# Eight-expert block on eight cores: experts in whole sequences, merged row maxima, smaller weight loads, a shorter last sum

### What is the reference?

```python
x = x + attn(layernorm(x))      # attn: layernorm, 16 heads of 8, causal softmax, wo, plus its own input
x = x + ffn(layernorm(x))
# ffn: 8 experts, hidden 512
gate = x @ W_gate
kth  = top_k(gate, 2)[0][..., -1:]
mask = softmax(where(gate >= kth, gate, -inf))
h = relu(einsum('bsd,edh->bseh', x, W1) + b1)
y = einsum('bseh,ehd->bsed', h, W2) + b2
out = (y * mask[..., None]).mean(axis=-2)
```

### Which lines change?

Four experts instead of five run in token halves; experts 4, 5 and 6 run over 512 tokens. In stages 1 to 3 the row maxima of four heads are three matmuls of 512 columns instead of eight of 128 and 256, while VectorE reduces each head as before. The weights come as sixteen loads of 256 KB into four buffers instead of eight of 512 KB into two; the bytes and the memory stay the same. The last share (second half of expert 7) is no longer added into `y_sum` by VectorE: matmuls with the identity add `y_sum` and the masked share in PSUM while turning them, and the second half's output is stored as two pieces of one tile each, one from ScalarE's queue. All the tables of order are replaced.

```diff
-EARLY = 5
+EARLY = 4
-WRAW = 2
+WRAW = 4
-    return [[(0, 0), (1, P)]] if half == 0 else [[(2, 0)], [(3, 0)]]
+MERGED = [1, 2, 3]
+def max_parts(s, h, u):
+    if STAGES[s][0] == 1:
+        return [(2 + u, [h], 0)]
+    if s in MERGED:
+        return [(0, [0, 1, 2, 3], 0)] if h == 0 else [(1, [2 * h - 2, 2 * h - 1], 0)]
+    return [(0, [h], 0), (1, [h], P)]
...
-                        last = t.matmul(bank_of(step)[:, at:at + w], q1[:, g, i * P:(i + 1) * P], kz[:, g, h, 0:w], start=True, stop=True)
+                        last = t.matmul(bank_of(step)[:, at:at + len(heads) * w].rearrange("p (h k) -> p h k", k=w),
+                                        q1[:, g, i * P:(i + 1) * P], kz[:, g, heads[0]:heads[-1] + 1, 0:w], start=True, stop=True)
...
-        w_raw = sb("w_raw", [P, WRAW, 2 * H])
+        w_raw = sb("w_raw", [P, WRAW, H])
...
-                    sp.wait_ge(w_lo_ready, 2 * (at - WRAW + 1))
+                    sp.wait_ge(w_lo_ready, at - WRAW + 1)
-                    sp.dma_start(w_raw[:, at % WRAW, :].rearrange("p (e h) -> p e h", e=2), w1_t[:, e:e + 2, :]).then_inc(w_loaded[n], 16)
+                    sp.dma_start(w_raw[:, at % WRAW, :], w1_t[:, e, :]).then_inc(w_loaded[at], 16)
...
+                    if n == len(SUMS) - 1:
+                        dve.wait_ge(y_ready, n)
+                        for i in range(2):
+                            part = slice(first + i * P, first + i * P + P)
+                            v.scalar_tensor_tensor(out=masked[:, part], in0=sum_banks[n % 2][:, i * P:i * P + P],
+                                                   scalar=b_t[:, E * C + e:E * C + e + 1], in1=mb[e][:, first // HALF, i * P:i * P + P], op0=ALU.add,
+                                                   op1=ALU.mult).then_inc(masked_ready, 1)
+                        return
...
+                elif k == "OA":
+                    pe.wait_ge(y_ready, len(SUMS) - 1)
+                    for tile in (2, 3):
+                        out_bank_free(pe, tile)
+                        t.matmul(out_banks[tile], y_sum[:, tile * P:(tile + 1) * P], ident[:, :], start=True, stop=False)
+                elif k == "OB":
+                    tile = step[1]
+                    pe.wait_ge(*last_masked(tile))
+                    t.matmul(out_banks[tile], masked[:, tile * P:(tile + 1) * P], ident[:, :], start=False, stop=True).then_inc(out_filled, 1)
...
+                elif k == "OB":
+                    tile = step[1]
+                    dve.wait_ge(out_filled, tile - 1)
+                    v.tensor_tensor(ob[:, tile, :], out_banks[tile], x1[:, tile, :], ALU.add).then_inc(ob_ready, 1)
...
+            sp.wait_ge(ob_ready, 1)
+            sp.dma_start(out_t[:, 0:2, :], ob[:, 0:2, :]).then_inc(out_stored, 16)
+            sp.wait_ge(ob_ready, 3)
+            sp.dma_start(out_t[:, 3, :], ob[:, 3, :]).then_inc(out_stored, 16)
+            sp.wait_ge(out_stored, 48)
```

More of the change, by code:

```diff
@@ L95, in mx @@
     t, h = divmod(m, HG)
-    return [("MX", t, h, u) for u in range(len(max_units(STAGES[t][0])))] if t <= LAST else []
+    if t > LAST or (t in MERGED and h == HG - 1):
+        return []
+    return [("MX", t, h, u) for u in range(1 + STAGES[t][0])]
 def direct(step):
@@ L169 @@
[L169 to L172, removed]
+    ('QS', 2, 0, 256): -0.6845,
+    ('ST', 0, 0, 0): -0.6322,
+    ('ST', 0, 1, 0): 1.6423,
+    ('YT', 1): 1.6936,
+    ('MX', 1, 2, 0): 1.6958,
+    ('KS', 3, 0, 256): 1.6964,
+    ('ST', 0, 2, 0): 1.6969,
+    ('MX', 1, 3, 0): 1.7023,
+    ('KP', 1): 2.0521,
+    ('ST', 0, 3, 0): 2.474,
+    ('MX', 2, 0, 0): 2.7279,
+    ('NMT', 1): 3.5299,
+    ('QP', 1): 3.8312,
+    ('VP', 0): 4.4793,
@@ L173 @@
+    ('MX', 2, 1, 0): 5.1273,
+    ('ST', 1, 0, 0): 5.1278,
+    ('KS', 0, 256, 256): 5.128,
+    ('MX', 2, 2, 0): 5.1296,
+    ('QS', 0, 256, 256): 5.1296,
+    ('QS', 3, 0, 256): 5.1296,
+    ('ST', 1, 1, 0): 5.1296,
+    ('ST', 1, 2, 0): 5.1297,
+    ('ST', 1, 3, 0): 6.5594,
+    ('MX', 2, 3, 0): 6.5797,
     ('PV', 0, 1): 7.05,
-    ('MX', 3, 0, 0): 7.6752,
-    ('ST', 1, 3, 0): 7.6757,
-    ('NMT', 2): 7.6761,
+    ('MX', 3, 0, 0): 7.2063,
+    ('NMT', 2): 7.3626,
+    ('KS', 1, 256, 256): 7.627,
@@ L241 @@
[L241 to L255, removed]
+    ('ST', 2, 3, 0): 11.5198,
+    ('MX', 4, 0, 1): 11.7978,
@@ new lines @@
+    ('NMT', 3): 12.0757,
+    ('KS', 2, 256, 256): 12.3511,
+    ('MX', 4, 1, 0): 13.0233,
+    ('MX', 4, 1, 1): 13.6954,
+    ('ST', 3, 0, 0): 14.0517,
+    ('ST', 3, 1, 0): 14.2744,
+    ('MX', 4, 2, 0): 14.3895,
+    ('MX', 4, 2, 1): 14.5046,
+    ('QS', 1, 256, 256): 14.5214,
+    ('ST', 3, 2, 0): 14.5275,
+    ('QS', 2, 256, 256): 14.528,
+    ('MX', 4, 3, 0): 14.5285,
+    ('MX', 4, 3, 1): 14.5296,
+    ('PV', 2, 0): 14.5296,
+    ('PV', 2, 1): 14.5296,
+    ('MX', 5, 0, 0): 14.5429,
+    ('ST', 3, 3, 0): 14.9949,
@@ new lines @@
+    ('MX', 5, 0, 1): 15.0548,
+    ('MX', 5, 1, 0): 15.4435,
+    ('NMT', 4): 15.548,
+    ('B1T',): 15.6524,
+    ('MX', 5, 1, 1): 15.8308,
+    ('ST', 4, 0, 0): 15.948,
+    ('MX', 5, 2, 0): 15.974,
+    ('ST', 4, 0, 1): 16.0,
+    ('KS', 3, 256, 256): 16.3708,
+    ('MX', 5, 2, 1): 16.4771,
+    ('ST', 4, 1, 0): 16.7492,
+    ('MX', 5, 3, 0): 16.8172,
+    ('ST', 4, 1, 1): 16.8512,
+    ('NT', 1): 16.8852,
+    ('MX', 5, 3, 1): 18.5131,
+    ('QS', 3, 256, 256): 18.5311,
+    ('ST', 4, 2, 0): 18.5491,
@@ new lines @@
+    ('MX', 6, 0, 0): 18.554,
+    ('ST', 4, 2, 1): 18.5552,
+    ('PV', 3, 0): 18.5558,
+    ('ST', 4, 3, 0): 18.5559,
+    ('NMT', 5): 18.6116,
+    ('MX', 6, 0, 1): 18.6195,
+    ('MX', 6, 1, 0): 18.6274,
+    ('ST', 4, 3, 1): 18.6288,
+    ('PV', 3, 1): 18.6302,
+    ('MX', 6, 1, 1): 19.4385,
+    ('ST', 5, 0, 0): 20.2468,
+    ('NT', 2): 20.4949,
+    ('MX', 6, 2, 0): 20.743,
+    ('ST', 5, 0, 1): 20.7464,
+    ('MX', 6, 2, 1): 20.7498,
+    ('ST', 5, 1, 0): 21.6067,
+    ('MX', 6, 3, 0): 21.6206,
@@ L256 @@
+    ('NT', 3): 21.7297,
+    ('MX', 6, 3, 1): 21.8389,
+    ('ST', 5, 1, 1): 22.0942,
+    ('MX', 7, 0, 0): 22.2828,
+    ('ST', 5, 2, 0): 22.3664,
+    ('PV', 4, 0): 22.4499,
+    ('PV', 4, 1): 22.4658,
+    ('PV', 4, 2): 22.5828,
+    ('MX', 7, 0, 1): 22.6998,
+    ('NMT', 6): 22.787,
+    ('MX', 7, 1, 0): 22.8742,
+    ('ST', 5, 2, 1): 22.9729,
+    ('ST', 5, 3, 0): 23.1408,
+    ('MX', 7, 1, 1): 23.2637,
     ('PV', 4, 3): 23.6852,
+    ('ST', 5, 3, 1): 23.8051,
     ('MX', 7, 2, 0): 23.9251,
-    ('ST', 6, 0, 0): 24.1651,
@@ L259 @@
[L259 to L265, removed]
+    ('AT', 0): 23.9551,
+    ('MX', 7, 2, 1): 24.0202,
+    ('ST', 6, 0, 0): 24.0853,
+    ('ST', 6, 0, 1): 24.7236,
+    ('MX', 7, 3, 0): 24.9524,
+    ('WO', 0): 26.1848,
+    ('MX', 7, 3, 1): 26.229,
+    ('ST', 6, 1, 0): 26.2732,
     ('ST', 6, 1, 1): 26.45,
-    ('NT', 4): 26.5148,
+    ('PV', 5, 0): 26.5361,
@@ L274 @@
     ('PV', 5, 3): 28.2,
[L275 to L283, removed]
+    ('ST', 6, 3, 1): 28.5276,
+    ('ST', 7, 0, 0): 28.9578,
+    ('GT', 0): 29.0421,
+    ('L1', 0): 29.1264,
+    ('ST', 7, 0, 1): 29.7755,
+    ('L1', 1): 29.7912,
+    ('ST', 7, 1, 0): 29.8068,
+    ('NT', 5): 29.8381,
+    ('L1', 2): 29.8694,
+    ('ST', 7, 1, 1): 30.011,
+    ('L1', 3): 30.0417,
     ('ST', 7, 2, 0): 30.4102,
@@ L301 @@
[L301 to L307, removed]
+    ('NT', 6): 31.907,
+    ('L1', 6): 31.968,
+    ('PV', 7, 0): 31.9985,
+    ('MKT', 0): 32.115,
+    ('PV', 7, 1): 32.1175,
+    ('PV', 7, 2): 32.120000000000005,
+    ('PV', 7, 3): 32.1556,
+    ('L1', 7): 32.1761,
+    ('L1', 8): 32.1864,
+    ('L1', 9): 32.5564,
+    ('NT', 7): 32.5564,
+    ('L1', 10): 32.5565,
+    ('L1', 11): 32.6758,
@@ L393 @@
[L393 to L400, removed]
+    ('L1', 16): 42.9288,
+    ('L2', 13): 44.7477,
+    ('L1', 17): 44.941,
+    ('L1', 18): 45.1343,
+    ('L2', 14): 45.5209,
+    ('L2', 15): 47.0673,
+    ('L1', 19): 47.3549,
+    ('MKT', 1): 47.434,
+    ('L1', 20): 47.5131,
+    ('L1', 21): 49.698,
+    ('L1', 22): 50.416,
@@ new lines @@
+    ('L1', 23): 50.7434,
+    ('L2', 16): 51.5797,
+    ('L1', 24): 52.0469,
+    ('L1', 25): 52.5141,
+    ('L1', 26): 52.7856,
+    ('L2', 17): 53.1637,
+    ('L1', 27): 53.5417,
+    ('L2', 18): 54.3392,
+    ('L1', 28): 54.8825,
+    ('L1', 29): 56.4677,
+    ('L2', 19): 56.8266,
+    ('L1', 30): 57.1855,
+    ('L2', 20): 57.9033,
+    ('L1', 31): 58.557,
+    ('L1', 32): 58.5575,
+    ('L2', 21): 58.5575,
+    ('L2', 22): 58.5575,
+    ('L1', 33): 58.5576,
+    ('L2', 23): 59.6828,
+    ('L2', 24): 60.808,
@@ new lines @@
+    ('L2', 25): 62.2365,
+    ('L1', 34): 62.7011,
+    ('L1', 35): 63.0109,
+    ('L2', 26): 63.3293,
+    ('L2', 27): 63.6477,
+    ('L1', 36): 64.2845,
+    ('L1', 37): 64.3885,
+    ('L2', 28): 64.645,
+    ('L2', 29): 65.087,
+    ('L2', 30): 65.1427,
+    ('L1', 38): 65.1705,
+    ('L1', 39): 65.1983,
+    ('L1', 40): 65.3469,
+    ('L1', 41): 66.3774,
+    ('L1', 42): 68.4194,
+    ('L2', 31): 69.0024,
+    ('L1', 43): 69.5855,
+    ('L1', 44): 69.935,
+    ('L2', 32): 70.2846,
```

(300 more changed lines are left out.)

528 lines of the change are left out of this document (125 added, 403 removed).

### What does the profiler show before the change?

How to read it: one execution, slowest core, us unless ns; L and a number is a source line. 1 busy time by engine, 2 the same in 40 slices (tenths; PEclk the granted TensorE clock), 3 DMA queues, 4 the chain that set the end, 5 groups by cost and what they waited for, 6 DMA issues and landing times.

```text
span 117.4 us, 2774 instructions; the slowest of 8 cores (115.9 to 117.4 us)
## 1 busy us (share of the span) xinstructions
PE 106.7 (91%) x853; PEld 91.2 (78%) x853; DVE 94.6 (81%) x299; ACT 78.0 (66%) x186; POOL 88.9 (76%) x115
## 2 busy tenths in 40 slices
PE   4978998999999999988999997996999999699970
PEld 4966888897787868756775887986999988688960
DVE  5589987869989897972998959899779957976981
ACT  2315768884999698669654787945999499846000
POOL 7299957789897848634988595576999999999700
PEclk9999999999999999999999999999999999999998
DMA  1760010117536150600245083000071000000003
GB/s 52 144 171 0 0 48 14 37 45 200 168 91 185 42 178 0 174 10 0 38 157 168 3 207 156 0 0 0 13 290 68 0 0 6 0 0 0 0 0 89
DMA packets 8893, 8.07 MB, mean 69 GB/s; under 512 B 1144, under 2 KB 7344, under 8 KB 8880
## 3 DMA queue, kind: packets, MB, share of 16 engines
q1 hardware_dynamic: 8448, 7.71, 22.7%
q10 hardware_dynamic: 432, 0.20, 0.6%
HBM read 6.84 MB, written 0.28 MB: 61 GB/s over the span
## 4 chain that ended last, share of the span: by engine, by line
PE 65%; DVE 10%; ACT 8%; issue 7%; DMA 5%; POOL 3%; DVEq 0%; POOLq 0%; ACTq 0%
PE shared L1536 9%; PE st_ps L1561 7%; PE pv_ps L1578 7%; PE st_ps L1486 6%; DMA w_raw<-in_w_dram 5%; PE shared L1629 3%; PE st_ps L1647 3%; PE shared L1631 3%; PE shared L1630 3%; PE st_ps L1650 2%; PE st_ps L1648 2%; POOL w_lo L1146 2%; PE shared L1503 2%; ACT p L1263 2%; PE pv_ps L1650 2%
## 5 line engine op out<-in xcount | busy, mean ns | idle before, releaser
L1346 DVE CUSTOM_DVE_ANT_0 junk<-shared,mask 128x128 f32<-128x128 f32 (+1 forms) x64 | 28.4, 487 | 3.6 <-issue 1.6
L1221 ACT ACTIVATE p<-st_ps 128x384 f32<-128x384 f32 (+1 forms) x48 | 24.2, 529 | 7.0 <-PE st_ps L1561 7.0
L1146 POOL TENSOR_TENSOR w_lo<-w_raw,w_hi 128x512 fp32r<-128x512 f32 x16 | 20.9, 1310 | 2.6 <-ACT w_hi L1233 1.7
L1140 POOL TENSOR_SCALAR_AFFINE_SELECT p<-p 128x256 f32<-128x256 f32 x32 | 12.8, 419 | 8.5 <-ACT p L1221 8.5
L1536 PE MATMUL shared<-kz,q 128*128 128x128 f32 (+1 forms) x64 | 18.6, 361 | 0.6 <-ACT q L1206 0.5
L1561 PE MATMUL st_ps<-q,kz 128*128 128x256 f32 x96 | 17.5, 283 | 0.8 <-ACT p L1221 0.8
L1039 POOL TENSOR_TENSOR kz<-p,kz 128x256 fp32r<-128x256 f32 (+1 forms) x15 | 14.3, 970 | 4.0 <-DVE p L1439 3.2
L1561 PEld LDWEIGHTS st_ps<-q,kz 128*128 128x128 f32 x96 | 14.7, 189 | 3.3 <-ACT p L1221 1.4
L1629 PE MATMUL shared<-x,w_lo 128*128 128x256 f32 (+1 forms) x44 | 13.6, 310 | 1.1 <-DVE p L1439 1.1
L1630 PE MATMUL shared<-x,w_hi 128*128 128x256 f32 (+1 forms) x44 | 13.0, 295 | 0.0
L1631 PE MATMUL shared<-x,w_hi 128*128 128x256 f32 (+1 forms) x44 | 13.0, 294 | 0.0
(11 more groups left out here) (143 smaller groups left out, 300.2 us busy)
## 6 DMA issues: line engine op xcount, KB each, us to landing
w_raw<-in_w_dram SPq DMA_DIRECT2D x8, 512.0 KB, 5.0
p<-masks SPq DMA_DIRECT2D x2, 768.0 KB, 5.5
kz<-x SPq DMA_DIRECT2D x24, 32.0 KB, 2.2
junk<-masks SPq DMA_DIRECT2D x2, 256.0 KB, 3.7
early<-in_x_dram SPq DMA_DIRECT2D x2, 128.0 KB, 3.8
out_dram<-xr SPq DMA_DIRECT2D x2, 128.0 KB, 1.8
wqkv_s<-in_wqkv_dram ACTq DMA_DIRECT2D x1, 192.0 KB, 3.3
wo_s<-in_wo_dram SPq DMA_DIRECT2D x1, 64.0 KB, 3.2
```

The source lines that it names most:

```text
L1140: g.affine_select(out=v, in_=v, compare_op=ALU.is_ge, fill=0.0, base=0, pattern=[[0, 2], [1, P]], channel_multiplier=-1).then_inc(p_masked, 1)
L1146: g.tensor_tensor(w_lo[:, n, part], w_raw[:, at % WRAW, part], w_hi[:, n, part].bitcast(F32), ALU.subtract).then_inc(w_lo_ready, 1)
L1221: a.activation(p[:, s % 2, h, 4 * u:4 * u + w // P, :].rearrange("p b q -> p (b q)"), st_ps[:, n % 2, 0:w], ACT.Exp, scale=scale).then_inc ...
L1346: last = v.tensor_tensor_reduce(out=junk[:, n % 2, at:at + w], in0=bank_of(step)[:, at:at + w], in1=mask[:, S - w:S], op0=ALU.add, op1=ALU ...
```

### What were the times without the change?

| what | before |
|---|---|
| time, median of 3 | 119.14 us (119.12 to 119.23) |
| profiled execution | 119.1 us, span 117.4 us on the slowest core |
| spans of the 8 cores | 115.9 to 117.4 us |
| granted TensorE clock, means by core | 0.995 to 1.000 |
| busy of the span | PE 91%, DVE 81%, POOL 76%, ACT 66% |
| chain that ended last | PE 65%, DVE 10%, ACT 8%, issue 7%, DMA 5%, POOL 3% |
| 15 to 30 us | PE busy 14.43 of 15.00 us |
| 90 to 105 us | PE 14.09, POOL 15.00 of 15.00 us |
| weight loads | 8 of 512 KB, median 5.0 us to landing |

### Did it help?

New time over old: 1.0124, so slower.

The changed kernel takes 120.77 us (median of 4, 120.35 to 121.5) against 119.19 us before (119.12 to 119.31): a ratio of 1.0124, 95% interval 1.008 to 1.0167. It is slower; 117.6 us was forecast, with a range up to 119.1 us.

The account below looks back on a forecast made before the run. TensorE was taken to bound most of the span, with a serial VectorE and TensorE chain ending it. Gains of 0.75, 0.3, 0.5 and 0.2 sum to 1.75 us, or 117.4; new waits made it 117.6 us (116.3 to 119.1).

Parts of the forecast that it names:

- path to a slower kernel: Merged matmuls wait for all heads' keys, TensorE runs dry around the second normalization; near 119.6 us, chance of slower 0.13.
- the sum: Four expected gains over the whole kernel added up to 1.75 us, giving 117.4 us before an allowance for new waits.
- Merged maxima: Attention stages 1 to 3: three matmuls of 512 columns take 0.69 us instead of 0.94 per stage; 0.75 us gained.
- Four experts in halves: Expert 4 over 512 tokens: cheaper GpSimd subtractions and evictions, against four fewer early chunks for TensorE; 0.3 us gained.
- The end: Final serial chain on VectorE and TensorE: one addition leaves, products and adds are pipelined in tiles; 0.5 us gained.
- Smaller weight loads: Weight loads land sooner and free their buffers earlier, though TensorE was mostly busy meanwhile; 0.2 us gained.

### Why was the prediction wrong?

The main cause of the slowdown is TensorE's clock. The change leaves TensorE with less to do in two places: near 14 us, ahead of the first merged row maxima, and near 73 us, where the normalized input of the second token half is transposed (the second transposition). Behind each the clock fell to 1.2 GHz for about 3.4 us on some cores; the slowest core of each of the four executions was one whose clock had dropped. With identity matmuls that nobody reads put into these two places, and everything else as changed, no core of the profiled execution fell there, one of 80 cores in ten executions shows a drop (without them, 15 of 32), and the ratio to the kernel before went from 1.0124 (1.008 to 1.0167) to 1.0009 (0.9977 to 1.004): about 1.4 us of 119.2 (0.0115 times 119.2; by the two intervals about 0.7 to 2.0). The Trainium skill, "TensorE: Matmul & The Clock Gate", section "What's actually happening", says of this clock that "the default state is throttled, and activity releases the throttle"; the trace agrees, as up to the experts' last matmuls the clock of the profiled execution fell only behind thinned stretches (TensorE busy 3.89 us of 5.10 instead of 4.54) and was kept when they were filled (5.00).

The prediction treated the clock as given, since the profile before shows it full on all stretches up to the end, and counted freed TensorE time as nothing but gain. That step failed, and it is the one that made the kernel slower: the filled-in matmuls show that the clock was full because TensorE was busy. The prediction's path to a slower kernel did name both places, merged maxima that need all heads' keys and TensorE running dry around the second normalization, but priced them as waits, near 119.6 us. The other half of the miss is the sum itself: at full clock, with the unread matmuls, the kernel took 119.32 us against 119.35 before, so of the 1.75 us added up nothing measurable came.

Point by point:

- *Merged maxima, 0.75 us gained.* The matmuls went from 64 to 49 as counted, but the first merged one stands 1.0 us later (15.44 against 14.43 us), behind keys that ScalarE makes head by head, and the first transposed scores came 1.0 us later too (16.90 against 15.91). The prediction had this dependence only in its other outcome, not in the sum. From there on attention did get shorter: its last product with V is evicted at 63.2 to 63.5 us on the cores that had not fallen by then, against 63.7 to 65.2 before, with the same number of experts' matmuls (21) ahead of it; how much of that is merging and how much the loads is not shown. With stage 1 by single heads and ScalarE's early order of before, the cores that kept their clock ended at 116.4 us in the mean instead of 117.1; with the unread matmuls besides, the ratio was 0.996 (0.9937 to 0.9984). That merging in stage 1 and ScalarE's order cost a part of the gain is so shown together; their shares were not measured apart.
- *Four experts in halves, 0.3 us gained.* This term had the wrong sign. On GpSimd a low part of 512 tokens took 1,297 to 1,656 ns by form and one of 256 tokens 765 to 850, so 0.04 to 0.23 us were saved per pair, where 0.14 was counted. Against that, TensorE waited 1.2 us for the second transposition on all eight cores (before, 0.6 us on one and nothing on the others), and on four of eight the clock fell behind it. And from there to the last second-layer matmul it took 41.4 us on the two cores at full clock, and 40.6 to 41.7 with the unread matmuls, against 39.7 to 39.9 before. Three matmuls that stood ahead of the second transposition before, 0.35 us, are in this; the rest is loss. With five experts in halves again, and their steps in their places of before, the wait was gone on seven of eight cores, none fell near 73 us, and the stretch behind took 39.7 to 39.9 us, though new waits near 34 to 36 us made that kernel slower as a whole (122.77 us). So expert 4 in whole sequences, with the order that came with it, cost about 1 us there beyond the three matmuls; which of its steps do is open, as the waits that the trace names in the stretch add up to no more than before (1.7 us on core 0 against 2.0).
- *The end, 0.5 us gained.* Only 0.1 us came. From the start of the last second-layer matmul to VectorE's last result it is 2.22 us (112.47 to 114.69 on core 0) against 2.27 to 2.33 before.

The timeline of the changed kernel's end, core 0:

```profile
112.42 0.43 DVE L1583 TENSOR_TENSOR attn<-attn,o_sb 128x256 f32<-128x256 f32 x1
...
112.90 0.71 PE L1787 MATMUL shared<-ident,attn 128*128 128x128 f32 x4
112.98 0.61 DVE L1571 SCALAR_TENSOR_TENSOR o_sb<-st_ps,b_t,p 128x128 f32<-128x128 f32 x2
...
113.45 0.38 PE L1602 MATMUL shared<-ident,attn 128*128 128x128 f32 x2
...
113.87 0.42 DVE L1586 TENSOR_TENSOR xr<-shared,x 128x256 f32<-128x256 f32 x1 [0.28 <-PE shared L1602]
114.21 0.48 DVE L1591 TENSOR_TENSOR xr<-shared,x 128x128 f32<-128x128 f32 x2
```

The addition of the last share left VectorE, but TensorE now turns `y_sum` by 0.71 us of identity matmuls and the first half by 0.38 after it, and VectorE takes that half's output first: the second half's adds start only at 114.21, although the masked products were done at 113.59. Behind VectorE's last result come 2.33 to 2.83 us by core until the end, against 2.26 to 2.43 before. Stores of 64 KB landed in 1.9 us on the slowest core (1.9 to 2.4 by core), those of 128 KB before in 1.8. The Trainium skill, "DMA: Bandwidth & Descriptors", section "Anatomy of one DMA — SWDGE (gpsimd) path", gives a transfer a fixed part that does not shrink with its size; these stores go by other queues, and the trace agrees in that half the bytes landed no sooner.

- *Smaller weight loads, 0.2 us gained.* The sign was right. On the slowest core loads land in 3.0 us instead of 5.0, and the 5% of the chain that they held is gone from the chain of the slowest core, where all DMA is 2%. On the slowest core before, TensorE had waited 0.8 us near 53 us for an exponential that the chain puts behind such a load; in the changed kernel no core waits there. No run put the old loads back, so this gain is read from the traces and not shown by itself.

What the full clock left of the forecast gain of 1.75 us was nothing measurable; with the early part mended as well it was 0.4%, about 0.5 us. The trace of the kernel with the unread matmuls shows where it went. Its second transposition starts at 71.0 to 71.7 us against 71.5 to 73.1 before (means 71.3 and 72.1), so attention and the loads had brought some 0.8 us, 0.35 of it by the three matmuls left for later. The experts' part behind it then took 41.1 us in the mean against 39.8 and lost all of that again.

### What carries over to other kernels?

Before work is taken from an engine whose clock follows its activity, look for the places where it already waits: shortening it there can cost more in clock than it gains in time. Look at every core's granted clock, since the slowest core decides and falls hit cores unevenly. A few unread matmuls in a wait are a cheap test of whether a loss is waiting or clock, and merging operations is to be priced with the wait for the last of their inputs.
